# A graph attention kernel: another order of the first three iterations, seven more waits on GpSimd, and the bias shifts summed in the aggregation's PSUM banks

### Which function is being tuned?

```python
mask = adj.astype(float32) + eye(256) > 0
for l in range(3):
    si, sj = x @ attn_w[l, :256], x @ attn_w[l, 256:]
    s = si[:, :, None] + sj[:, None, :] + attn_b[l]
    s = where(mask, where(s >= 0, s, 0.2 * s), -inf)
    h = layernorm(x + softmax(s) @ x, g1[l], beta1[l])
    ff = gelu(h @ W1[l] + b1[l]) @ W2[l] + b2[l]
    x = layernorm(h + ff, g2[l], beta2[l])
out = layernorm0(x_in + x)
```

### What does the change do?

The calls of the first three iterations are put in another order on SyncE (loads and transposes), TensorE, ScalarE, VectorE and GpSimd; the loop behind them stays as it was. GpSimd gets seven more waits on semaphores. The shifts are summed in columns of xb instead of in f2_bank and f1_bank: layers 0 and 2 in its first bank, layer 1 in its second. So TensorE waits for the first residual before them, for add_bias(0) before the third shift, and for all three add_bias calls before the second aggregation; the wait for them before hidden(0, 2) is gone.

```diff
@@ -131,7 +131,7 @@
         xb = psum("xb", [P, 2 * 512], F32)
         f1_bank = [psum(f"f1_bank{i}", [P, TOK], F32) for i in range(NB1)]
         f2_bank = psum("f2_bank", [P, T, D], F32)
-        shift_ps = [f2_bank[:, 0, 0:FC], f2_bank[:, R, 0:FC], f1_bank[2][:, 0:FC]]
+        shift_ps = [xb[:, l % 2 * 512:l % 2 * 512 + FC] for l in range(L)]
         xb_agg = xb[:].rearrange("p (t d) -> p t d", t=T)
 
 
@@ -333,60 +333,60 @@
 
             load_x(0)
             load_attn()
-            load_columns()
             load_adj(0)
             load_x(1)
             load_adj(1)
             load_x(2)
+            load_columns()
             load_w1(0)
-            load_x(3)
+            store_mask(0)
             transpose_p_high(0)
             load_adj(2)
-            store_mask(0)
             transpose_p_low(0)
+            load_x(3)
+            load_w1(1)
+            load_adj(3)
             store_mask(1)
-            load_w1(1)
-            load_w1(2)
             transpose_p_high(1)
             load_w2(0)
-            load_adj(3)
-            transpose_p_low(1)
+            load_w1(2)
             transpose_n_high(0)
             store_mask(2)
+            transpose_p_low(1)
+            store_mask(3)
             transpose_n_low(0)
             load_x(4)
+            load_adj(4)
             load_rows()
             load_x(5)
             transpose_p_high(2)
-            store_mask(3)
+            store_mask(4)
...
@@ -484,51 +484,55 @@
                 mm.then_inc(s_b1ps, FC)
 
             pe.wait_ge(s_ident, 1)
+            scores(0)
             columns()
-            scores(0)
             scores(1)
             scores(2)
             aggregate(0, 0)
             aggregate(0, 1)
+            pe.wait_ge(s_y, T * 1)
             shift_through_w1(0)
+            pe.wait_ge(s_y, T * 1)
             shift_through_w1(1)
+            scores(3)
+            pe.wait_ge(s_b1, 1)
+            pe.wait_ge(s_y, T * 1)
             shift_through_w1(2)
-            aggregate(1, 0)
-            aggregate(1, 1)
-            scores(3)
             pe.wait_ge(s_whi, 1)
             pe.wait_ge(s_w1lo, KD)
             hidden(0, 0)
+            pe.wait_ge(s_b1, 3)
+            aggregate(1, 0)
             hidden(0, 1)
-            pe.wait_ge(s_b1, L)
+            aggregate(1, 1)
             hidden(0, 2)
+            scores(4)
+            hidden(0, 3)
             pe.wait_ge(s_whi, 2)
             pe.wait_ge(s_w2lo, 1)
             project(0, 0)
-            hidden(0, 3)
-            scores(4)
             hidden(0, 4)
             project(0, 1)
             hidden(0, 5)
             project(0, 2)
+            aggregate(2, 0)
             hidden(0, 6)
-            aggregate(2, 0)
+            aggregate(2, 1)
+            project(0, 3)
+            project(0, 4)
             hidden(0, 7)
-            project(0, 3)
-            aggregate(2, 1)
-            project(0, 4)
+            project(0, 5)
             hidden(1, 0)
-            project(0, 5)
+            project(0, 6)
             hidden(1, 1)
-            project(0, 6)
+            project(0, 7)
             hidden(1, 2)
-            project(0, 7)
+            scores(5)
+            hidden(1, 3)
+            project(1, 0)
             aggregate(3, 0)
-            hidden(1, 3)
+            hidden(1, 4)
             aggregate(3, 1)
...
@@ -679,91 +683,91 @@
 
             act.wait_ge(s_warm, 1)
             act.activation(warm[:], warm[:], ACT.Exp)
+            x_high(0)
             leaky(0)
             exps(0)
             p_high(0)
-            x_high(0)
             leaky(1)
             exps(1)
             p_high(1)
             x_high(1)
             split_w1_high(0)
-            leaky(2)
             normalise1(0)
             n_high(0)
             split_w2_high(0)
+            leaky(2)
             exps(2)
+            p_high(2)
             split_w1_high(1)
-            x_high(2)
-            p_high(2)
+            leaky(3)
             act.wait_ge(s_b1, 1)
             gelu(0, 0)
             g_high(0, 0)
+            x_high(2)
             gelu(0, 1)
             g_high(0, 1)
             gelu(0, 2)
+            gelu(0, 3)
+            g_high(0, 2)
+            g_high(0, 3)
             normalise1(1)
-            g_high(0, 2)
+            gelu(0, 4)
             n_high(1)
-            gelu(0, 3)
-            gelu(0, 4)
-            g_high(0, 3)
-            leaky(3)
+            exps(3)
             g_high(0, 4)
             gelu(0, 5)
...
@@ -984,114 +988,114 @@
             row_bias(0)
             row_max(0)
             negative_max(0)
+            make_mask(1)
             node_dots(1, 1)
             node_dots(1, 0)
+            p_low(0)
+            denominator(0)
             node_dots(2, 1)
+            row_bias(1)
+            row_max(1)
             columns()
-            make_mask(1)
-            denominator(0)
-            row_bias(1)
-            p_low(0)
+            make_mask(2)
             node_dots(2, 0)
-            row_max(1)
             negative_max(1)
-            make_mask(2)
+            row_bias(2)
             node_dots(3, 1)
-            row_max(2)
             residual(0, 0)
-            denominator(1)
-            row_bias(2)
             residual(0, 1)
             layer_norm1_stats(0)
             node_dots(3, 0)
+            row_max(2)
+            row_bias(3)
+            add_bias(0)
+            make_mask(3)
             p_low(1)
+            denominator(1)
             split_w1_low(0, 0)
-            row_bias(3)
             split_w1_low(0, 1)
             n_low(0)
             negative_max(2)
-            make_mask(3)
-            add_bias(0)
+            row_max(3)
             add_bias(1)
+            negative_max(3)
+            add_bias(2)
+            node_dots(4, 1)
+            denominator(2)
+            make_mask(4)
+            node_dots(4, 0)
             residual(1, 0)
-            add_bias(2)
+            gl(0, 0)
             residual(1, 1)
-            row_max(3)
             layer_norm1_stats(1)
-            node_dots(4, 1)
-            gl(0, 0)
-            node_dots(4, 0)
+            gl(0, 1)
             p_low(2)
-            gl(0, 1)
             gl(0, 2)
-            negative_max(3)
+            split_w1_low(1, 0)
+            gl(0, 3)
+            row_bias(4)
+            n_low(1)
+            residual(2, 0)
+            row_max(4)
+            gl(0, 4)
+            residual(2, 1)
+            gl(0, 5)
+            layer_norm1_stats(2)
+            gl(0, 6)
+            p_low(3)
+            denominator(3)
             node_dots(5, 1)
-            n_low(1)
-            denominator(2)
-            gl(0, 3)
-            gl(0, 4)
-            row_bias(4)
-            split_w1_low(1, 0)
-            make_mask(4)
+            gl(0, 7)
             node_dots(5, 0)
-            denominator(3)
-            residual(2, 0)
-            gl(0, 5)
-            residual(2, 1)
-            p_low(3)
-            gl(0, 6)
-            row_max(4)
-            gl(0, 7)
-            layer_norm1_stats(2)
             negative_max(4)
             gl(1, 0)
             make_mask(5)
...
@@ -1271,34 +1275,41 @@
                                        base=r * P, pattern=[[-1, N]], channel_multiplier=1)
             v.then_inc(s_const, 3)
 
+            pool.wait_ge(s_dots, 20)
             x_low(0)
             x_low(1)
+            pool.wait_ge(s_y, 4)
             rstd(0, 0)
+            pool.wait_ge(s_bias, 3)
             split_w2_low(0)
-            x_low(2)
-            rstd(0, 1)
-            shift_rows()
             pool.wait_ge(s_row, 48)
             skip_scale(0)
+            shift_rows()
+            rstd(0, 1)
+            x_low(2)
+            pool.wait_ge(s_nlo, 2)
             pool.wait_ge(s_shift, 1)
             skip_shift(0)
             skip_scale(1)
+            skip_shift(1)
+            rstd(0, 2)
+            pool.wait_ge(s_conv, 6)
             x_low(3)
-            rstd(0, 2)
-            skip_shift(1)
             skip_scale(2)
             rstd(1, 0)
-            skip_shift(2)
-            rstd(0, 3)
-            x_low(4)
             pool.wait_ge(s_row2, 48)
             new_x_scale(0)
+            x_low(4)
+            rstd(0, 3)
+            pool.wait_ge(s_nlo, 4)
             new_x_shift(0)
+            split_w2_low(1)
+            skip_shift(2)
             rstd(1, 1)
             new_x_scale(1)
             new_x_shift(1)
-            split_w2_low(1)
             rstd(0, 4)
+            pool.wait_ge(s_w1lo, 5)
             x_low(5)
 
             def iteration(u, agg_, exp_, dots_, fin_, split):
```

More of the change, by code:

```diff
@@ L360, in _ @@
             transpose_p_high(2)
-            store_mask(3)
+            store_mask(4)
             transpose_p_low(2)
+            load_x(6)
             transpose_n_high(1)
-            load_adj(4)
             load_adj(5)
+            load_adj(6)
             transpose_n_low(1)
             transpose_p_high(3)
-            store_mask(4)
-            load_adj(6)
```

(134 more changed lines are left out.)

### What does the profiler show before the change?

The page is one execution under the profiler, slowest core; times in us unless marked ns, Lnnn a source line. Parts: engine busy times, 40 slices in busy tenths (PEclk is TensorE's granted clock), DMA queues, the critical chain, the costliest instruction groups (busy, mean ns, idle before and its releaser), DMA issues.

```text
span 1230.1 us, 24884 instructions
## 1 busy us (share of the span) xinstructions
PE 1174.8 (96%) x8353; PEld 828.6 (67%) x8353; DVE 1022.5 (83%) x3326; ACT 1020.0 (83%) x1846; POOL 824.1 (67%) x628
## 2 busy tenths in 40 slices
PE   2888899999999999999999999999999999999995
PEld 2755567677677767767776776777777677776663
DVE  7989898889878778887887888888898988887655
ACT  4777788888888888888888888888899999999663
POOL 1535577656666665766666575666788888887876
PEclk9789999999999999999999999999999999999998
DMA  8766445345323222323322223333343354444422
GB/s 258 191 159 150 87 95 129 87 91 106 71 54 62 59 53 53 61 52 55 62 57 53 53 62 55 54 63 55 75 99 94 87 119 100 92 104 95 107 59 68
DMA packets 248748, 107.15 MB, mean 87 GB/s; under 512 B 204936, under 2 KB 240812, under 8 KB 248620
## 3 DMA queue, kind: packets, MB, share of 16 engines
q1 hardware_dynamic: 248620, 105.57, 38.8%
HBM read 42.62 MB, written 12.58 MB: 45 GB/s over the span
## 4 chain that ended last, share of the span: by engine, by line
PE 84%; DVE 1%; POOL 1%; issue 0%; ACT 0%; ACTq 0%; POOLq 0%; DVEq 0%
PE f_bank L467 37%; PE f_bank L455 36%; PE xb L442 9%; PE s_bank L428 1%; POOL stage L1231 0%; POOL x_store L1222 0%; POOL x_store L1226 0%; DVE g_lo L936 0%; DVE stage L1173 0%; DVE x_store L1165 0%; DVE bs L915 0%; DVE x_store L947 0%; DVE x_store L1152 0%; DVE bs L1177 0%; DVE bs L1155 0%
## 5 line engine op out<-in xcount | busy, mean ns | idle before, releaser
L467 PE MATMUL f_bank<-w_hi,g_hi 128*128 128x256 bf16 x1532 | 418.2, 273 | 2.7 <-DVE g_lo L936 2.2
L467 PE MATMUL f_bank<-w_lo,g_hi 128*128 128x256 bf16 x1532 | 418.1, 273 | 0.0
L467 PE MATMUL f_bank<-w_hi,g_lo 128*128 128x256 bf16 x1532 | 418.0, 273 | 0.0
L651 ACT ACTIVATE f_bank<-f_bank,cols 128x512 f32<-128x512 f32 x384 | 252.5, 658 | 111.3 <-PE f_bank L455 110.6
L936 DVE TENSOR_TENSOR g_lo<-f_bank,g_hi 128x512 bf16<-128x512 f32 x384 | 261.6, 682 | 87.1 <-ACT g_hi L659 86.6
L455 PE MATMUL f_bank<-nt_hi,w_hi 128*128 128x512 f16 x768 | 292.4, 381 | 15.1 <-DVE g_lo L936 14.8
L455 PE MATMUL f_bank<-nt_hi,w_lo 128*128 128x512 f16 x768 | 292.7, 381 | 0.0
L455 PE MATMUL f_bank<-nt_lo,w_hi 128*128 128x512 f16 x768 | 292.5, 381 | 0.0
L659 ACT ACTIVATE g_hi<-f_bank 128x512 bf16<-128x512 f32 x384 | 227.3, 592 | 57.0 <-PE f_bank L467 54.5
L1222 POOL TENSOR_TENSOR x_store<-x_store,g_row 128x1024 f32<-128x1024 f32 x47 | 151.1, 3214 | 135.5 <-DVE x_store L947 135.5
L467 PEld LDWEIGHTS f_bank<-w_hi,g_hi 128*128 128x128 bf16 x1532 | 150.1, 98 | 58.9 <-issue 5.5
(11 more groups left out here) (85 smaller groups left out, 2025.2 us busy)
## 6 DMA issues: line engine op xcount, KB each, us to landing
x_store<-in_x SPq DMA_DIRECT2D x16, 512.0 KB, 4.7
stage<-in_adj SPq DMA_DIRECT2D x16, 512.0 KB, 5.1
mask<-mask_store SPq DMA_DIRECT2D x32, 256.0 KB, 2.9
stage<-in_x SPq DMA_DIRECT2D x16, 512.0 KB, 4.0
out<-stage SPq DMA_DIRECT2D x15, 512.0 KB, 3.2
x_store<-in_L_gnn_W SPq DMA_DIRECT2D x6, 1024.0 KB, 7.1
mask_store<-mask SPq DMA_DIRECT2D x16, 256.0 KB, 2.8
pt_hi<-p_hi SPq DMA_TRANSPOSE x48, 3.1
```

The source lines that it names most:

```text
L467: mm = pe.matmul(f2_bank[:, t, :], a[q % 3][:, t * P:(t + 1) * P], b[:, l, c, :], start=(c == 0 and i == 0 and t % 2 == 0), stop=(c == FC ...
L651: act.activation(f1_bank[q % NB1][:], f1_bank[q % NB1][:], ACT.Gelu, bias=b1_col[:, l, c:c + 1])\
```

### How fast was the old version?

| what | us |
| --- | --- |
| time, median of 3 (1232.3 to 1236.97) | 1236.6 |
| the profiled execution's own time | 1231.8 |
| its span | 1230.1 |
| TensorE busy (96%) | 1174.8 |
| VectorE busy (83%) | 1022.5 |
| ScalarE busy (83%) | 1020.0 |
| GpSimd busy (67%) | 824.1 |
| TensorE busy in 0 to 20 / 20 to 40 / 40 to 60 | 2.45 / 14.92 / 17.09 |
| TensorE busy in 60 to 80 / 80 to 100 / 100 to 120 / 120 to 140 | 14.95 / 20.00 / 15.89 / 16.38 |
| VectorE busy in 80 to 100 / 100 to 120 | 19.75 / 19.66 |
| TensorE busy in 240 to 1100 (860 us) | 860.00 |

### Faster or slower?

The edit saved 1.2% of the run time.

The kernel took 1220.6 us (median of 4, 1220.1 to 1223.5) against 1235.8 us before (its median with a fourth execution): ratio 0.9884, 95% interval 0.9866 to 0.9902, 15.2 us less. The two profiled executions differ by less, 1231.8 and 1220.4 us, with spans of 1230.1 and 1218.7 us: 11.4 us to look for. The other 3.8 us stand in no trace. They go with TensorE's mean granted clock: it was 0.985 in the profiled execution before and 0.986 to 0.987 in those of the changed kernel, but 0.980 to 0.983 in 18 of 19 later executions of the kernel before, which took 1234.6 us or more.

What follows compares the result with a forecast made beforehand. Until about 180 us TensorE's waits on VectorE bound the kernel, then TensorE's own work. Gains of 8 us at one block and 4 us later, less 2 us for new stalls, made 10 us: 1226 us, range 1216 to 1236.

Steps and rivals of the forecast that it cites:

- 8 of the 12 us: Start of the kernel: 8 us at the block begun at 65.05 us, 4 us more from later g_lo waits and contention.
- VectorE as the limit of the start: Up to about 180 us: TensorE stood idle 14.8 us for g_lo and 9.5 us for row maxima, both VectorE's.
- The standing of VectorE: VectorE instructions stretched beside GpSimd's large subtractions: an estimated 5.8 us excess, most of it given back by the new waits.
- The first hidden block: Needs no bias, and the second aggregation leaves the shift matmuls' shadow: start near 46 us instead of 49.84 us.
- The first aggregation: Begins some 3 us earlier because mask 1, p_low(0) and row_max(1) move up.
- The hidden block that had begun at 65.05 us: Moves up about 8 us, since its g_lo no longer stands behind two dots and an n_low.
- The 4 us for what comes later: Behind the block begun at 65.05 us: 4 us more gained from later g_lo waits and contention.
- New stalls: A 2 us loss: x_low(3) held for mask 5, and TensorE at a lower clock for longer.
- The other side: VectorE stays the limit between 60 and 140 us; about 1238 us, unchanged; chance 0.24 of landing within 0.5%.
- The new banks: Shift matmuls wait for the first residual, no earlier than 29.6 us; the second aggregation leaves their shadow.

### Why was the prediction right, and where its sum was not?

The forecast was 1226 us, in a range of 1216 to 1236 us; the kernel took 1220.6 us. The forecast named the mechanism, VectorE's time lost beside large GpSimd operations, and the right part of the kernel. But it let 8 of the 12 us that it hoped to gain come at one block, by an earlier start and a better order in front of it, and there 2.9 us came; the new order and banks without the waits gave 1.9 us in all. The terms of its sum were mis-sized, and that they came near the 11.4 us of the two profiles is in part luck.

The main cause. Before, VectorE instructions of the first three iterations stood still while a large GpSimd operation ran beside them: a dot product of 0.41 us took 4.28 us beside the 4.25 us in which GpSimd made the low half of W2. The g_lo behind (the low half of the hidden activations, which VectorE makes and TensorE needs) came late and TensorE waited. In the changed kernel the same VectorE instructions were busy for 188.96 us instead of 206.86 us ahead of the last 1000 us, which did not change, and TensorE's waits for g_lo fell from 17.0 to 3.6 us. Three findings show that this is the gain. With the seven waits alone taken away the changed kernel took 1234.2 us, VectorE's time was back at 207.14 us and the waits for g_lo at 14.5 us. With GpSimd's operations of these iterations cut to a sixteenth of their columns, the kernel before, in its old order and without waits, took 1215.8 us, with 3.7 us of waits for g_lo. And the same cut brought the changed kernel to 1217.5 us with its waits and 1219.0 us without them, so without large operations to keep apart, order and waits do nothing measurable.

That GpSimd's results merely came earlier does not explain it. Without the waits they are free to come earlier, and the kernel was 13.6 us slower. And in the first 180 us the profile lists no wait of VectorE or TensorE that GpSimd ended, before or in the changed kernel; ScalarE had 4.0 us of them in both, and 1.1 us in the narrowed kernel before.

Waits and order work only together. The seven waits added to the old order gave 1239.0 us, 2.9 us slower; the new order and banks without the waits gave 1.9 us. The waits release each GpSimd operation behind a certain VectorE step, and the new order puts behind it VectorE steps that do not stand beside it; the traces show this between 108 and 115 us, and for the other waits it is inferred.

Point by point:

- VectorE as the limit of the start, with 14.8 us of TensorE's idle time for g_lo at the hidden blocks and 9.5 us for row maxima: right for g_lo, which fell to 2.3 us. The wait for the row maxima fell to 4.5 us (4.5 or 4.6 us in every kernel with the new order), but the wait for the node dots rose from 6.2 to 9.1 us, so little was won there.
- The standing of VectorE, estimated at 5.8 us in the first 48 us: this term was too small. VectorE's busy time fell by 17.9 us. The trace of before held more behind those rows: two dot products and a p_low of 2.03, 2.56 and 3.35 us between 56 and 65 us, right ahead of a wait of 5.72 us of TensorE, and dot products at 110, 113 and 131 us of 2.57, 2.56 and 4.28 us, right ahead of waits of 4.07 and 3.62 us.
- The first hidden block at some 46 us instead of 49.84 us: wrong, it began at 49.99 us. The first aggregation came 1.5 us earlier (24.46 against 25.96 us), not 3 us, and the matmuls that sum the shifts took 19.3 us (12.51 + 6.83) instead of 15.66 us, at a granted clock of 0.56 and 0.50 instead of 0.66 (the time of one matmul times that clock is 0.11 us in all three).
- The hidden block that had begun at 65.05 us, expected 8 us earlier because its g_lo no longer stood behind two dots and an n_low: it came at 62.18 us, 2.9 us earlier. What its g_lo had stood behind was one call of the dots (four instructions, two of them stretched) and a stretched p_low; that wait of 5.72 us did go. The 4 us for what comes later were 8.5 us (11.4 - 2.9, in the two profiles). That these two errors nearly cancel in the 10 us is the luck.
- New stalls, put at 2 us: the one for x_low(3), held for mask 5, did not come in the changed kernel (in the old order the same wait cost TensorE 3.0 us). The lower clock did come, in the shift matmuls. Not counted were 7.4 us of other waits: 2.9 us more for the node dots, 2.2 us for the transposed p_lo, 1.2 us without a shown cause, 1.1 us for the first residual.
- The other side, 1238 us, with VectorE still the limit between 60 and 140 us: TensorE was idle there for 1.7 us instead of 12.8 us (20.00 less its busy time, over the four 20 us stretches), though 3.9 us of idle time are new between 140 and 160 us. With the waits taken away this case nearly came true, at 1234.2 us.
- The new banks, which the forecast had as a help to the second aggregation: with the old banks put back the kernel took 1218.5 us. They gave nothing that shows and may cost 2 us; the intervals overlap, so that stays open.

The trace agrees with a rule of the Trainium skill, "SBUF — State Buffer", section "Who interferes with whom": a VectorE instruction with two SBUF inputs contends with a GpSimd instruction that reads SBUF. By the same section of the Trainium skill one with at most one SBUF input, outside the modes that use two ports, does not contend. Here the dot product, with two SBUF inputs, took 4.28 us beside GpSimd, and gl, with one input in PSUM, took 0.68 us beside GpSimd as it does alone.

What is left. The largest meeting that remains in the changed kernel lies in the loop, which the change did not touch: a split_w1_low of 1.28 us took 5.17 us beside split_w2_low, and TensorE waited 2.12 us behind it. VectorE, GpSimd and TensorE of the changed kernel:

```profile
150.01 5.17 DVE L969 SCALAR_TENSOR_TENSOR w_lo<-x_store,cols,w_hi 128x1024 bf16<-128x1024 f32 x1
```

```profile
150.03 4.07 POOL L1263 TENSOR_TENSOR w_lo<-x_store,w_hi 128x2048 bf16<-128x2048 f32 x1
```

```profile
155.84 0.39 PE L455 MATMUL f_bank<-nt_hi,w_hi 128*128 128x512 f16 x1 [2.12 <-DVE g_lo L940]
```

Which of the seven waits carries how much was not tried, and no trace shows where the 3.8 us lie by which the medians differ more than the two profiles.

### What carries over to other kernels?

Where VectorE is the limit, look in its timeline for single instructions several times as long as others of their form, and look what GpSimd ran in that moment; add them up over the whole stretch before reordering anything. Semaphore waits that have no data behind them, on GpSimd, were worth 13.6 us here, in an order in which the VectorE steps behind the release did not stand (those with an operand from PSUM and bn_stats, between 108 and 115 us); put into an order that was not made for them, the same waits mostly moved the meetings and cost 2.9 us.

### What did the runs show of the hardware that was not expected?

How small an instruction may stand: in the changed kernel without its waits nzm, on 128x4 elements, took 4.04 us beside GpSimd's split of W2, against 0.16 us when it ran again at 51.37 us. That GpSimd operation took 6.04 us from 41.27 us on, against 4.08 us for the same call in the changed kernel, so a meeting can lengthen either side. It began while VectorE ran split_w1_low and n_low, up to 43.37 us, and nzm ended with it at 47.3 us: as if GpSimd had first stood behind VectorE for 2 us, and then nzm behind GpSimd.

The shift matmuls, one column each in f32, kept TensorE busy all the time, and its granted clock was at or near its lower level meanwhile. The changed kernel, by stretch:

```profile
30.00:42.00 12.00, 11.95 (x63) 11.96 (x63) 11.92 (x35) 9.55 (x14) 4.10 (x5) 0.56 0.88 240
43.00:50.00 7.00, 7.00 (x36) 7.00 (x35) 1.99 (x11) 6.56 (x15) 3.88 (x1) 0.50 0.98 269
50.00:54.00 4.00, 4.00 (x14) 1.91 (x15) 3.73 (x16) 1.21 (x1) 0.00 (x0) 0.50 1.00 338
```

The granted clock was 0.50, the level of 1.2 GHz, from 43 to 54 us, and a hidden matmul that began in the last of these stretches took 0.63 us instead of 0.38 us. Under the hidden and aggregation matmuls that followed it rose to 0.88 in 54 to 60 us and 1.00 in 60 to 62 us.
